# Rounding in idle PSUM banks, with the floor of the rounder on GpSimd

**Profile.** How to read it: one execution, slowest core, us unless ns; L and a number is a source line. 1 busy time by engine, 2 the same in 40 slices (tenths; PEclk the granted TensorE clock), 3 DMA queues, 4 the chain that set the end, 5 groups by cost and what they waited for, 6 DMA issues and landing times. The chain is left out here.

```text
span 2357.5 us, 27124 instructions
## 1 busy us (share of the span) xinstructions
PE 2105.9 (89%) x9270; PEld 1683.2 (71%) x9270; DVE 1676.1 (71%) x2891; ACT 714.5 (30%) x1247; POOL 782.7 (33%) x807
## 2 busy tenths in 40 slices
PE   4778758889889988999999999991889999999998
PEld 3666646677777777788888888871668778877876
DVE  6898838888888888867544544545888768767753
ACT  5666612232223222222211211211432332232232
POOL 5777624444444444433222222222411101101100
PEclk9898879999999999999999999996999999999999
DMA  3444311121122221233321212332201100110100
GB/s 134 152 165 135 111 59 59 67 72 63 70 70 72 76 68 67 67 108 112 112 72 54 63 63 72 116 99 82 89 14 45 45 28 18 45 36 9 36 18 18
DMA packets 96836, 168.75 MB, mean 72 GB/s; under 512 B 9267, under 2 KB 21683, under 8 KB 96708
## 3 DMA queue, kind: packets, MB, share of 16 engines
q1 hardware_dynamic: 96708, 167.14, 21.2%
HBM read 112.54 MB, written 54.56 MB: 71 GB/s over the span
## 5 line engine op out<-in xcount | busy, mean ns | idle before, releaser
L782 POOL TENSOR_TENSOR h_quantised<-h_quantised,h_rounders 128x512 f32<-128x512 f32 x128 | 149.2, 1166 | 741.0 <-DVE h_quantised L776 741.0
L1024 DVE TENSOR_TENSOR h_quantised<-h_quantised,pUp 128x512 f32<-128x512 f32 x128 | 87.5, 684 | 247.1 <-ACT h_quantised L938 247.1
L1398 DVE SCALAR_TENSOR_TENSOR h<-p3R,gate_scales,h 128x512 f32<-128x512 f32 x264 | 197.7, 749 | 39.1 <-ACT h L1500 28.8
L113 PE MATMUL pY<-mx_w_hi,hT_hi 128*128 128x512 f32 x512 | 220.7, 431 | 3.2 <-DVE x_quantised L1053 3.2
L113 PE MATMUL pGate<-mx_w_hi,xT_hi 128*128 128x512 f32 x512 | 207.3, 405 | 6.9 <-DVE xT_lo L1018 3.9
L113 PE MATMUL pY<-mx_w_lo,hT_hi 128*128 128x512 f32 x512 | 208.8, 408 | 0.0
L113 PE MATMUL pY<-mx_w_hi,hT_lo 128*128 128x512 f32 x512 | 208.3, 407 | 0.0
L113 PE MATMUL pGate<-mx_w_hi,xT_lo 128*128 128x512 f32 x512 | 204.2, 399 | 0.0
L113 PE MATMUL pGate<-mx_w_lo,xT_hi 128*128 128x512 f32 x512 | 204.1, 399 | 0.0
L113 PE MATMUL pUp<-mx_w_hi,xT_lo 128*128 128x512 f32 x512 | 202.3, 395 | 0.0
L113 PE MATMUL pUp<-mx_w_lo,xT_hi 128*128 128x512 f32 x512 | 202.2, 395 | 0.0
(11 more groups left out here) (186 smaller groups left out, 5009.0 us busy)
## 6 DMA issues: line engine op xcount, KB each, us to landing
w_tiles<-in_w_tiles SPq DMA_DIRECT2D x48, 256.0 KB, 3.3
xT_hi<-x_quantisedT_hi SPq DMA_DIRECT2D x48, 256.0 KB, 2.7
xT_lo<-x_quantisedT_lo SPq DMA_DIRECT2D x48, 256.0 KB, 3.4
x_quantised<-x_after_half_ffn SPq DMA_DIRECT2D x48, 256.0 KB, 2.6
x_tiles<-in_x SPq DMA_DIRECT2D x16, 512.0 KB, 3.9
ctx_tiles<-in_ctx SPq DMA_DIRECT2D x16, 512.0 KB, 5.3
ctx_transposed<-in_ctxT SPq DMA_DIRECT2D x16, 512.0 KB, 4.9
x_after_attention<-x_tiles SPq DMA_DIRECT2D x16, 512.0 KB, 3.0
```

The costliest lines, as they stand in the source:

```text
L113: mm = pe.matmul(out, stationary[a], moving[b], start=first and n == 0, stop=last and n == 2)
L782: pool.tensor_tensor(V_, V_, A_, ALU.subtract).then_inc(sub, 1)
L1024: dve.tensor_tensor(V_, V_, pU[u % 2][:], ALU.mult).then_inc(h_ready, 1)
L1398: dve.scalar_tensor_tensor(out=H[:, h], in0=ring(b * DB + g)[:], scalar=gate_s[:, b * DB + g:b * DB + g + 1], in1=H[:, h], op0=ALU.mult, o ...
```

**Starting point.**

- median of 3 runs: 2360.2 us
- profiled execution: its time / its span: 2359.33 / 2357.5 us
- TensorE busy (matmuls): 2105.9 us, 89% of the span
- VectorE busy: 1676.1 us, 71%
- ScalarE busy: 714.5 us, 30%
- GpSimd busy: 782.7 us, 33%
- mean granted TensorE clock: 0.954
- fused VectorE operation that reads one PSUM bank (L1398, 128x512): 749 ns
- h scaled by inverse (L769, in 400 to 950 us) / h plus rounder (L776): 789 / 692 ns

**Computes.**

```python
def _L0_xattn_ref(q, k, v):
    scaled = jnp.einsum('bsd,bse->bde', q, k) * scale
    attn = jax.nn.softmax(scaled, axis=1)
    return jnp.einsum('bde,bse->bsd', attn, v)

def _mx_dequant(t):
    blocks = t.reshape(rows, feat // _BLOCK, _BLOCK)        # _BLOCK = 32
    max_abs = jnp.max(jnp.abs(blocks), axis=-1)
    scales = jnp.maximum(max_abs / _FP8_MAX, _EPS)          # 448, 1e-30
    q = (blocks / scales[..., None]).astype(jnp.float8_e4m3fn).astype(jnp.float32)
    return (q * scales[..., None]).reshape(rows, feat)

def _mx_linear(x2d, w):
    return _mx_dequant(x2d) @ _mx_dequant(w).T
...
    gate = _mx_linear(x2d, gate_w)
    up = _mx_linear(x2d, up_w)
    h = jax.nn.silu(gate) * up
    out = _mx_linear(h, down_w)
...
x = x + jnp.tanh(g_xattn[0]) * _L0_xattn_ref(_layernorm(x, axis=-1), ctx_2048, ctx_2048)
x = x + jnp.tanh(g_ffn[0]) * _L0_ffn_ref(_layernorm(x, axis=-1), L0_ffn_gate_w, L0_ffn_up_w, L0_ffn_down_w)
```

**Change tried.** In attention and in the MX layer the scaled tile is no longer written back to SBUF but to a PSUM bank that is idle at that time: for h the bank of `up`, for x and for the second half of the weights the `gate` bank of the unit before, and in attention `pWeightsT`. The block maxima and inverses go to PSUM too. ScalarE reads the bank for its magnitude, and VectorE joins floor and addition in one operation that reads the rounder from SBUF and the scaled tile from PSUM, and writes SBUF. The floor that the subtraction needs is applied once more to the rounder by GpSimd, ahead of its subtraction. New waits keep the banks apart: gate and up of a unit wait for the rounded tiles of the unit before (`h_front`, `x_front`, `w_front`) instead of `h_ready`. The order of work is changed too: x is rounded within one unit, statistics come later in a tick, low parts of weights come earlier, and the second weight tile of a tick is turned between the two halves of the output product.

```diff
@@ attention, GpSimd @@
                 pool.wait_ge(w_front, i + 1)
+                pool.tensor_scalar(A[:, i % 2], A[:, i % 2], ROUNDER_MIN, None, ALU.max).then_inc(w_max_ready, 1)
+                pool.wait_ge(w_max_ready, i + 1)
                 pool.tensor_tensor(w, w, A[:, i % 2], ALU.subtract).then_inc(w_sub, 1)
...
             for t in range(T_ALL):
                 if 0 <= t - 2 < B:
                     v_lo(t - 2)
-                if t < B:
-                    k_lo(t)
-                if t + 1 < B:
-                    rstd_of(t + 1)
                 if at_tick(t - 1, 1) is not None:
                     w_values(at_tick(t - 1, 1))
                 if t < B:
+                    k_lo(t)
+                if t < B:
                     q_lo(t)
+                if t + 1 < B:
+                    rstd_of(t + 1)
                 if at_tick(t, 0) is not None:
                     w_values(at_tick(t, 0))
@@ attention, ScalarE @@
-                act.activation(A[:, i % 2], L[:, i % NL], ACT.Abs, scale=ROUNDER_GAIN).then_inc(w_abs, 1)
+                act.activation(A[:, i % 2], pT[:], ACT.Abs, scale=ROUNDER_GAIN).then_inc(w_abs, 1)
...
                 if t < B:
                     q_hi(t)
+                if at_tick(t - 1, 0) is not None:
+                    w_high(at_tick(t - 1, 0))
                 if scored:
                     e_hi(n, 2)
                     e_hi(n, 3)
+                if at_tick(t - 1, 1) is not None:
+                    w_high(at_tick(t - 1, 1))
+                if scored:
+                    v_hi(n)
                 if at_tick(t, 0) is not None:
                     w_absolute(at_tick(t, 0))
-                if at_tick(t - 1, 0) is not None:
-                    w_high(at_tick(t - 1, 0))
-                if scored:
-                    v_hi(n)
                 if at_tick(t, 1) is not None:
                     w_absolute(at_tick(t, 1))
-                if at_tick(t - 1, 1) is not None:
-                    w_high(at_tick(t - 1, 1))
@@ attention, VectorE @@
-            def w_values(i):
+            def w_values(i, first):
                 w = L[:, i % NL].rearrange("p (k i) -> p k i", i=BLOCK)
-                scale, rinv = w_scale[:, i % NL], w_rinv[:, i % NL]
+                values = pT[:].rearrange("p (k i) -> p k i", i=BLOCK)
+                scale, inner = w_scale[:, i % NL], pT[:, 512 - NS:512]
                 dve.wait_ge(w_loaded[i % NL], loaded_at(i, NL))
-                dve.tensor_reduce(scale, w, AX.X, ALU.max, apply_absolute_value=True).then_inc(w_order, 1)
+                if first and i:
+                    dve.wait_ge(w_lo, i)
+                elif i:
+                    dve.wait_ge(w_front, i)
+                else:
+                    dve.wait_ge(weights_ready, 2)
+                dve.tensor_reduce(inner, w, AX.X, ALU.max, apply_absolute_value=True).then_inc(w_order, 1)
...
-                dve.tensor_tensor(w, w, rinv.unsqueeze(2).to_broadcast([P, NS, BLOCK]), ALU.mult).then_inc(w_order, 1)
+                dve.tensor_tensor(values, w, inner.unsqueeze(2).to_broadcast([P, NS, BLOCK]), ALU.mult).then_inc(w_order, 1)

             def w_round(i):
                 dve.wait_ge(w_abs, i + 1)
-                dve.tensor_scalar(A[:, i % 2], A[:, i % 2], ROUNDER_MIN, None, ALU.max).then_inc(w_max_ready, 1)
-                dve.wait_ge(w_max_ready, i + 1)
-                dve.tensor_tensor(L[:, i % NL], L[:, i % NL], A[:, i % 2], ALU.add).then_inc(w_front, 1)
+                dve.scalar_tensor_tensor(out=L[:, i % NL], in0=A[:, i % 2], scalar=ROUNDER_MIN, in1=pT[:],
+                                         op0=ALU.max, op1=ALU.add).then_inc(w_front, 1)
...
-                if t + 1 < B:
-                    norm_stats(t + 1)
-                    norm_aggregate(t + 1)
                 if scored:
                     maximum(n, 0)
-                if at_tick(t - 2, 1) is not None:
-                    w_low(at_tick(t - 2, 1))
-                if scored:
                     maximum(n, 1)
...
                     inverse_sums(n, 1)
-                if at_tick(t, 0) is not None:
-                    w_values(at_tick(t, 0))
+                if at_tick(t - 1, 0) is not None:
+                    w_low(at_tick(t - 1, 0))
                 if scored:
                     e_lo(n, 2)
                     e_lo(n, 3)
+                if at_tick(t - 1, 1) is not None:
+                    w_low(at_tick(t - 1, 1))
+                if at_tick(t, 0) is not None:
+                    w_values(at_tick(t, 0), True)
+                if t + 1 < B:
+                    norm_stats(t + 1)
+                    norm_aggregate(t + 1)
                 if at_tick(t, 0) is not None:
                     w_round(at_tick(t, 0))
-                if at_tick(t - 1, 0) is not None:
-                    w_low(at_tick(t - 1, 0))
                 if at_tick(t, 1) is not None:
-                    w_values(at_tick(t, 1))
+                    w_values(at_tick(t, 1), False)
                 if outed:
                     add_out(o)
@@ attention, TensorE @@
-            def out(n):
+            def out(n, tiles):
...
-            def turn_w(i):
+            def turn_w(i, fronts):
                 pe.wait_ge(w_back, i + 1)
+                pe.wait_ge(w_front, fronts)
...
                 if 0 <= o < B:
-                    out(o)
+                    out(o, range(0, DB // 2))
                 if at_tick(t - 1, 1) is not None:
-                    turn_w(at_tick(t - 1, 1))
+                    turn_w(at_tick(t - 1, 1), w_first(t))
+                if 0 <= o < B:
+                    out(o, range(DB // 2, DB))
@@ MX layer @@
-        w_base = {i: (i - FIRST_W) * W_SPAN // (LAST_W - FIRST_W) for i in range(FIRST_W, LAST_W)}
+        w_base = {i: (i - FIRST_W) * W_SPAN // 2 // (LAST_W - FIRST_W) * 2 for i in range(FIRST_W, LAST_W)}
...
-        def quantise_round(dve, absolute, largest, front, n, V_, A_):
+        def quantise_round(dve, absolute, front, n, values, target, A_):

             dve.wait_ge(absolute, n + 1)
-            dve.tensor_scalar(A_, A_, ROUNDER_MIN, None, ALU.max).then_inc(largest, 1)
-            dve.wait_ge(largest, n + 1)
-            dve.tensor_tensor(V_, V_, A_, ALU.add).then_inc(front, 1)
+            dve.scalar_tensor_tensor(out=target, in0=A_, scalar=ROUNDER_MIN, in1=values,
+                                     op0=ALU.max, op1=ALU.add).then_inc(front, 1)
...
+            pool.tensor_scalar(A_, A_, ROUNDER_MIN, None, ALU.max).then_inc(largest, 1)
+            pool.wait_ge(largest, n + 1)
             pool.tensor_tensor(V_, V_, A_, ALU.subtract).then_inc(sub, 1)
...
+        def x_front_at(u):
+
+            v = (u + 3) // 2
+            return v if u % 2 and u >= first and 0 <= v < NT else None
...
                 if u >= 2:
-                    pe.wait_ge(h_ready, u - 1)
+                    pe.wait_ge(h_front, u - 1)
+                if x_front_at(u - 1) is not None:
+                    pe.wait_ge(x_front, x_front_at(u - 1) + 1)
+                if w_at(u - 1, 0) is not None:
+                    pe.wait_ge(w_front, w_at(u - 1, 0) - FIRST_W + 1)
...
                     turn_x((u + 1) // 2)
+                if w_at(u, 2) is not None:
+                    turn_w(w_at(u, 2))
                 if 0 <= u < NU:
                     gate_up(u)
-                if w_at(u, 2) is not None:
-                    turn_w(w_at(u, 2))
...
+            def idle_banks(u):
+
+                if 1 <= u <= NU:
+                    dve.wait_ge(h_front, u)
+                return pG[(u - 1) % 2], pU[(u - 1) % 2]
...
             def hidden(u):
-                V_ = V[:, u % 2]
+                values = pU[u % 2][:]
                 dve.wait_ge(silu_ready, u + 1)
-                dve.tensor_tensor(V_, V_, pU[u % 2][:], ALU.mult).then_inc(h_ready, 1)
+                dve.tensor_tensor(values, V[:, u % 2], values, ALU.mult).then_inc(h_ready, 1)
                 dve.wait_ge(h_ready, u + 1)
-                quantise_front(dve, h_order, u, V_, h_scale[:, u % 2], rinv[:, 0])
+                quantise_front(dve, h_order, u, values, values, pG[u % 2][:, 0:NS], h_scale[:, u % 2], rinv[:, u % 2])
```

More of the change, by code:

```diff
@@ L624, in weigh_ctx @@
                 mm.then_inc(cw_added, 1)
-            def out(n):
+            def out(n, tiles):
                 h = n % 2
                 pe.wait_ge(vlo_ready, (n + 1) * 2)
-                for e in range(DB):
+                for e in tiles:
                     at = n * DB + e
@@ L658, in _ @@
                 if at_tick(t - 1, 0) is not None:
-                    turn_w(at_tick(t - 1, 0))
+                    turn_w(at_tick(t - 1, 0), w_first(t))
                 if 0 <= o < B:
-                    out(o)
+                    out(o, range(0, DB // 2))
                 if at_tick(t - 1, 1) is not None:
-                    turn_w(at_tick(t - 1, 1))
+                    turn_w(at_tick(t - 1, 1), w_first(t))
+                if 0 <= o < B:
+                    out(o, range(DB // 2, DB))
```

(92 more changed lines are left out.)

14 lines of the change are left out of this document (6 added, 8 removed).

**Estimate beforehand.** No engine was taken as always at its limit where the change acts: TensorE waits for VectorE, directly or through GpSimd. 2360 - 58 (MX layer) - 35 (attention) = 2267 us, range 2225 to 2325 us.

**After the run.** New time over old: 0.9625, so faster.

The changed kernel takes 2272.6 us (median of 4 runs, 2272.2 to 2273.1) against 2361.3 us for the kernel before in its 4 runs. The ratio is 0.9625 with a 95% interval of 0.9608 to 0.9642.

The account below looks back on a forecast made before the run.

Parts of the forecast that it names:

- 58 us in the MX layer: Early half of the MX layer: up to 66 us saved, taken as 58 for GpSimd's added pass and remaining waits.
- 35 us in attention: Attention: of 48.2 us that TensorE waited for the low part of weight tiles, 35 us would be saved.
- VectorE is the feeder that TensorE waits for: Early MX layer: TensorE waits for VectorE, directly or through GpSimd; lighter VectorE work saves up to 66 us.
- 550 - 484 = 66 us: Early MX layer: 2237 matmuls at 4.62 per us take 484 us instead of 550, up to 66 us saved.
- The end state, TensorE as the only limit: Early MX layer: VectorE falls well below TensorE, so the stretch becomes TensorE's, 484 us instead of 550.
- forecast 690: VectorE's scaling of an x tile in the MX layer: 690 ns instead of 1324 with one operand in PSUM.
- forecast 750: VectorE's fused addition for an x tile in the MX layer: 750 ns instead of 1554, one operand in PSUM.
- 13 us for the later statistics and the shared bank together: Attention: later statistics and one bank serialising two weight tiles leave 35 of the 48 us as gain.
- the extra pass: GpSimd gets one more pass per tile, estimated at 0.6 to 1.1 us, in the MX layer's term.
- The named way to the other side: Gate and up matmuls wait for the rounded tile, attention's ticks grow 2 us: about 2385 us; slower had chance 0.05.

**Why the prediction came out in its range, and which steps failed.**

The main cause of the measured outcome is the new order of work in the MX layer (the first layer's FFN, whose operands are rounded in blocks): an activation tile x is scaled and rounded within one unit of work instead of two, weight tiles start on every second unit only, and they are turned ahead of the gate and up products. With this order and the new waits, but the old arithmetic and all operands in SBUF, the layer went from 1261.4 to 1199.7 us. With the new arithmetic alone in the old order (floor and addition as one VectorE operation, and the floor once more on GpSimd), it took 1294.4 us. With both, and PSUM operands, it takes 1167.2 us.

**The total was right, its two terms were not.** The forecast of 2267 us was 2360 minus 58 us in the MX layer minus 35 us in attention. Measured were 94 us less in the MX layer and 7 us more in attention (about 5 us more in the mean of all runs with either attention), 87 us less by the spans. The two errors cancelled; that the total, 2272.6 us, came so near is luck.

**Failed step: "VectorE is the feeder that TensorE waits for", so its lighter load brings the MX gain.** With only the order changed VectorE was busy 93% instead of 85% of the stretch from 400 to 900 us, and the layer got 62 us shorter. With floor and addition joined in the old order it was busy 70%, and the layer got 33 us longer. TensorE's waits in that stretch before the change (total us, times, longest) were of two kinds, 24.4 us in 7 waits behind the low part of x (`xT_lo`, written by VectorE) and 20.0 us in 15 waits behind the x tile that GpSimd finishes. In the run with VectorE at 70% the first kind was gone, and the second had grown to 63.3 us in 22 waits. So VectorE's load did stand behind some waits, but the journey of the x tile, with GpSimd's extra pass on it, cost more.

That journey has five hand-overs: ScalarE normalises x, VectorE scales it, ScalarE writes the rounder, VectorE adds it, GpSimd finishes the tile, and TensorE turns it. In the old order VectorE scaled x in an odd unit and rounded it in the next, GpSimd finished it after that unit's h tile, and TensorE turned it in the unit after. The tile view of `x_quantised` before, 600 to 700 us (min, median and max ns, first and last start):

```profile
L784 POOL TENSOR_TENSOR x_quantised<-x_quantised,x_scales x5: 1046/1047/1051, 600.3 to 685.0; 128x512 f32<-128x512 f32 x5
L862 PE MATMUL pXT<-identity,x_quantised x20: 270/273/332, 601.4 to 686.5; 128*128 128x128 f32 x20
```

GpSimd's first product ends at 600.3 + 1.05 = 601.35 us, and TensorE starts at 601.4 us: it stood waiting. In the changed kernel, the same view and stretch:

```profile
L878 PEld LDWEIGHTS pXT<-identity,x_quantised x21: 139/141/143, 608.0 to 699.9; 128*128 128x128 f32 x21
L795 POOL TENSOR_TENSOR x_quantised<-x_quantised,x_scales x6: 1050/1052/1055, 599.6 to 691.5; 128x512 f32<-128x512 f32 x6
```

The product that starts at 691.5 ends at 692.6 us and is turned from 699.9 us on: the tile lies ready for 7.3 us. A pass of 1490 ns on GpSimd fits into that: with the floor back on VectorE the layer took 1170.2 us, no less than the 1167.2 us with the pass.

**What the order consists of.** With the weight tile turned behind gate and up as before, but x scaled and rounded within one unit and weight tiles started on even units, the layer took 1211.5 us: 50 of the 62 us. Turning the weights ahead of gate and up brought the other 12. The 50 us have two possible sources that no run separates. One is the x tile that is ready earlier. The other is that x tiles are turned in odd units only, so that with even starts no unit turns both kinds. Before, some units did: the weight tile was turned into the same bank behind x's turning and the gate and up products, and waited up to 3.7 us for VectorE to write the low part of x from that bank.

**A long wait of TensorE costs more than its length.** One of those waits in the kernel before, with matmuls ahead of it and behind it (start us, duration us, in brackets the wait):

```profile
626.93 0.40 PE L113 MATMUL pUp<-mx_w_lo,xT_hi 128*128 128x512 f32 x1
627.16 0.39 PE L113 MATMUL pUp<-mx_w_hi,xT_lo 128*128 128x512 f32 x1
631.26 1.09 PE L862 MATMUL pXT<-identity,w_tiles 128*128 128x128 f32 x4 [3.71 <-DVE xT_lo L1018]
633.43 0.63 PE L113 MATMUL pY<-mx_w_lo,hT_hi 128*128 128x512 f32 x1
633.86 0.63 PE L113 MATMUL pY<-mx_w_hi,hT_lo 128*128 128x512 f32 x1
```

and the two windows around it:

```profile
628.00:632.00 4.00, 0.73 (x4) 0.77 (x5) 3.02 (x5) 0.63 (x1) 1.89 (x2) 0.77 0.00 0
632.00:636.00 4.00, 4.00 (x14) 3.32 (x13) 1.54 (x3) 1.08 (x2) 0.00 (x0) 0.50 0.55 197
```

TensorE idled 3.7 us, and behind it the granted clock was 0.50, the 1.2 GHz level: matmuls followed each other every 0.43 us instead of every 0.23. This agrees with the Trainium skill, page "TensorE: Matmul & The Clock Gate", section "What's actually happening": the clock is throttled after idling, and activity releases it. Not every wait had this price. With the order alone TensorE waited 16.2 us from 400 to 900 us, never over 0.8 us at a time, and the granted clock was 1.00 over the stretch; with the weights turned late it waited 29.5 us, never over 1.8 us, at 1.00 too. The length of a wait alone doesn't decide it: in the run with VectorE at 70% a wait of 1.93 us that ended at 502.5 us was followed by a clock of 0.50 from 504 to 506 us. After the change the clock is 1.00 through the whole stretch.

The forecast took 550 - 484 = 66 us from the matmul rate, which includes the clock, but for the stretch from 400 to 950 us only, and trimmed it to 58. Scaled to the whole layer with x tiles (339 to 988 us before, 649 us) it would have been 66/550 x 649 = 78 us, and the rate reached was 2355/500 = 4.71 per us rather than 4.62. The end state, TensorE as the only limit, was forecast rightly; its extent was mis-sized, and its cause misread.

**The last 32 us of the MX layer: either half of the new arithmetic would have done.** On top of the order, the joined floor and addition with all operands in SBUF gave 1169.1 us; the PSUM operand with a separate floor on VectorE gave 1170.2 us; both gave 1167.2 us. VectorE, at 93% with the order alone, was at 86% and 82% in the first two, and in both TensorE was busy throughout from 400 to 900 us; the second half adds only 2 to 3 us. One rival stays. With the order alone, 12.5 of TensorE's 16.2 us of waiting were for rounded tiles, by waits that only PSUM operands need. Without those waits the order might bring more than 62 us and the arithmetic less than 32. The durations agree with the forecast for the scaling (1324 to 695 ns, forecast 690) and were below it for the addition (1554 to 687 ns, forecast 750).

The Trainium skill, page "SBUF — State Buffer", section "SBUF: two separate sides", says that a VectorE operation with two SBUF inputs and a GpSimd operation that reads SBUF exclude each other for a whole instruction. The rows agree in sign: with the operands back in SBUF the x addition took 1224 instead of 687 ns, and the h scaling 893 instead of 699 ns. The scaling of x, though, took only 742 ns there, and 1324 ns with the same order and operands once the floor was back on VectorE. So a price read in one kernel doesn't carry over to another; that it is the moment against GpSimd's work that decides is likely but not shown.

**Failed step: attention would get back 35 of the 48 us of waiting.** The wait for the low part of the weights did vanish, and VectorE lost 32 us of 200 from 60 to 290 us. But two things went into the loop that sets a tick (one sample's turn in attention). The statistics of the next sample moved behind the weights' work; GpSimd now waited for them. GpSimd's waits from 60 to 290 us in the changed kernel:

```profile
POOL var_eps L314 <- DVE mean_var L471: 40.4, 13, 5.6
```

And GpSimd's floor passes, 1493 ns each, stand between that and the low part of v, which TensorE waits for. With the statistics moved back alone the first gate matmul, with which the MX layer begins, came at 324.7 us instead of 345.9, with only the floor moved back (in both stages) at 333.4 us. The forecast left 13 us for the later statistics and the shared bank together, and counted the extra pass only in the MX layer. Of 35 us forecast, statistics in the old place deliver 339.0 - 324.7 = 14 us. Both moved back together weren't tried.

**The named way to the other side did not come.** The forecast's way to a slower kernel was that gate and up matmuls wait for the rounded tile, and that attention's tick gets 2 us longer. In the changed kernel the first cost nothing: TensorE had no wait at all from 400 to 900 us. The tick of attention did get longer, by 0.6 us and not by 2 (17.1 to 17.7 us: the first and last matmul groups of `pCtxWeighted`, 15 ticks apart, start at 32.6 and 289.0 us before, at 29.5 and 294.9 us after).

**What stays open.** PSUM operands in the old order, without GpSimd's extra pass, weren't tried, since the banks would be held over two units; so 33 us is what the joined floor and addition with that pass does in the old order, not what a lighter VectorE would do by itself. The share of the even starts in the 50 us, and what the order brings without the waits for PSUM banks, stay open too. The borders of the stages come from one profiled execution of each kernel; three kernels with the same MX layer gave 1166.8, 1167.2 and 1167.3 us for it. The run with the order alone and the one with late turning were timed once each.

**What to carry to other kernels.**

When an engine is busy 85% and the one behind it waits, ask first how long a single tile travels through all the hand-overs and where in program order each step stands; rounding x within its unit and keeping the two kinds of turning in different units brought 50 us here while the feeding engine got busier. Work moved to an idle engine lengthens that journey: harmless where the tile then lies ready for 7 us, but in the old order, where TensorE was already waiting for the tile, the layer got 33 us longer. Price moved statistics and added passes by the loop they join, and judge a change that mixes order and arithmetic stage by stage, since two mis-sized terms can add up to a right total.

**What the runs showed of the hardware.**

- In the changed kernel GpSimd took 1490 ns for a maximum with a constant over 128x512 bf16 in place, more than for a two-operand subtraction of the same size in float32 (1165 ns), and five times VectorE's 293 ns. With the old order and all operands in SBUF the same pass over h took 1754 ns. The Trainium skill, page "GPSIMD Engine Reference", section "Engine selection", calls one-input work on GpSimd roughly line-rate; here the one-input pass was the slowest of the three, and the measurement decides.
- VectorE's fused operation with a bf16 rounder in SBUF and a float32 tile in PSUM took 687 ns, no longer than a plain two-operand one (695 ns). The price of 750 ns that the forecast took from another fused operation was 60 ns too high.
- A wait of TensorE of 3.7 us was followed by matmuls every 0.43 instead of 0.23 us at a granted clock of 0.50, while 29.5 us of waits of at most 1.8 us each, spread over 500 us, left the granted clock of the stretch at 1.00.
- TensorE stayed fully busy with VectorE at 86% and GpSimd at 86% of 500 us (the run with the MX operands in SBUF and the floor on GpSimd): engines whose operations get longer beside each other (GpSimd's last product for h 1319 instead of 1049 ns) cost nothing here, where the tiles lie ready ahead of their use.
